# Attention: VectorE ends the mixer's norm of a sequence in the middle of a body, not at its end

### What does this kernel compute?

```python
def layernorm2d(x, w, b):                      # over tokens and features of a sequence
    m = jnp.mean(x, axis=(-2, -1), keepdims=True)
    v = jnp.mean((x - m) ** 2, axis=(-2, -1), keepdims=True)
    return (x - m) / jnp.sqrt(v + EPS) * w + b
...
f = jax.nn.gelu((y @ W1 + b1) @ W2 + b2, approximate=False)
h = layernorm2d(y + f, ln2_w, ln2_b)           # the mixer's norm of the change
...
x = _layernorm(h, axis=-1)                     # attention, 12 heads of 16
qkv = x @ qkv_w.T + qkv_b                      # q, k are then RMS-normed per head
w = softmax(einsum('bhnd,bhmd->bhnm', q, k) * scale)
h = h + einsum('bhnm,bhmd->bhnd', w, v) @ proj_w.T + proj_b
...
h = h + ffn(_layernorm(h, axis=-1))            # soft mixture of 32 experts
```

### Which lines change?

VectorE's `centre` and `scale` of sequence 4 + n are taken from behind the body and put into it, behind `keep_max(n, 1)` and ahead of `row_max(n, 2, 1)`. Nothing else changes: the same instructions on the same data, with the same waits, in bodies 0 to 3.

```diff
@@ -1203,6 +1203,9 @@
                     divide(n - 1)
                 row_max(n, 2, 0)
                 keep_max(n, 1)
+                if n < WIDE:
+                    centre(LAST, 1, n)
+                    scale(LAST, 1, n)
 
                 row_max(n, 2, 1)
                 if fill:
@@ -1293,9 +1296,6 @@
 
             for n in range(BATCH):
                 body(n)
-                if n < WIDE:
-                    centre(LAST, 1, n)
-                    scale(LAST, 1, n)
             divide(BATCH - 1)
             add(BATCH - 1)
             out_stats(BATCH - 1)
```

### What did one profiled run look like?

One profiled execution on the slowest core, in us unless ns is written; L12 is line 12 of the kernel. 1 busy time (PEld: TensorE's weight loads), 2 busy tenths in 40 slices (PEclk: granted clock), 3 DMA queues, 4 the chain that ended last, 5 costly groups with the idle time before them and its releaser, 6 DMA issues. The chain is left out here.

```text
span 542.5 us, 13583 instructions
## 1 busy us (share of the span) xinstructions
PE 514.5 (95%) x5421; PEld 422.2 (78%) x5421; DVE 315.8 (58%) x743; ACT 252.8 (47%) x823; POOL 103.1 (19%) x189
## 2 busy tenths in 40 slices
PE   6999999999999999999978899899989999999996
PEld 5888888965565566666867664588889999999985
DVE  3348679677767767755227866577723444434443
ACT  1244343456566567644347658757732322323220
POOL 6380000021042144041223760000100000000000
PEclk9999999999999999999989999899999999999999
DMA  6190000000000000000074000600059999899733
GB/s 246 29 316 3 2 0 1 2 1 1 1 1 2 1 1 1 2 2 1 1 306 160 2 2 2 234 1 2 1 221 408 314 359 383 319 325 310 196 53 123
DMA packets 20722, 58.80 MB, mean 108 GB/s; under 512 B 3042, under 2 KB 9796, under 8 KB 20548
## 3 DMA queue, kind: packets, MB, share of 16 engines
q1 hardware_dynamic: 14756, 49.47, 24.7%
q0 software_dynamic: 1056, 4.33, 4.2%
q10 hardware_dynamic: 4848, 4.13, 2.6%
HBM read 53.21 MB, written 4.33 MB: 106 GB/s over the span
## 5 line engine op out<-in xcount | busy, mean ns | idle before, releaser
L1152 DVE TENSOR_REDUCE qk<-banks 128x4 f32<-128x1024 f32 x48 | 58.8, 1225 | 39.5 <-PE banks L615 39.5
L2092 PE MATMUL banks<-slots_t,w 64*128 64x128 f32 x1344 | 80.7, 272 | 1.1 <-PEq L1323 1.1
L2092 PEld LDWEIGHTS banks<-slots_t,w 64*128 64x128 f32 x1344 | 79.1, 188 | 1.5 <-issue 1.3
L615 PE MATMUL banks<-qk_t 16*128 16x256 f32 x384 | 54.4, 400 | 2.6 <-DVE qk L1152 2.4
L622 PE MATMUL banks<-qk_t 17*128 17x256 f32 x384 | 54.4, 400 | 0.0
L615 PEld LDWEIGHTS banks<-qk_t 16*128 16x128 f32 x384 | 33.2, 184 | 20.3 <-issue 13.7
L2195 DVE TENSOR_REDUCE tokens<-banks 128x192 f32<-128x384 f32 x32 | 17.8, 557 | 47.2 <-PE banks L2123 47.2
L931 ACT ACTIVATE wk_t<-banks 128x512 f32<-128x512 f32 x48 | 26.1, 595 | 32.8 <-PE banks L622 32.8
L355 POOL TENSOR_TENSOR qk<-qk,att_rms 128x384 f32<-128x384 f32 x14 | 11.4, 837 | 150.6 <-ACT att_rms L903 150.6
L2165 ACT ACTIVATE yn_t<-banks,b_sb 128x128 f32<-128x128 f32 x64 | 18.3, 368 | 45.3 <-PE banks L2092 45.3
L2165 ACT ACTIVATE tokens<-banks,b_sb 128x128 f32<-128x128 f32 x64 | 18.3, 369 | 44.7 <-PE banks L2092 44.7
(11 more groups left out here) (251 smaller groups left out, 1128.6 us busy)
## 6 DMA issues: line engine op xcount, KB each, us to landing
w<-in_w SPq DMA_DIRECT2D x28, 768.0 KB, 10.6
w<-in_w2e SPq DMA_DIRECT2D x24, 384.0 KB, 11.9
yn_t<-in_w SPq DMA_DIRECT2D x4, 768.0 KB, 10.3
yn_t<-in_w2e SPq DMA_DIRECT2D x8, 384.0 KB, 12.5
rows_scratch<-tokens ACTq DMA_DIRECT2D x28, 96.0 KB, 7.5
yn_all<-rows_scratch POOLq DMA_DIRECT2D x7, 384.0 KB, 9.8
w<-in_w_slot SPq DMA_DIRECT2D x4, 576.0 KB, 8.9
w_slot<-in_w_slot SPq DMA_DIRECT2D x3, 576.0 KB, 5.7
```

The source lines that it names most:

```text
L615: last_best = nc.tensor.matmul(g.ps[MAXES[hh]][:, half * SEQ:(half + 1) * SEQ], g.qk_t[bn_ % 2][row:row + HDIM, bq, 0, half * P:(half + 1) ...
L1152: nc.vector.tensor_reduce(to, flat(MAXES[0], MAXES[1] + 1).rearrange("p (h t n) -> p h t n", h=2, n=SEQ), AX.X, ALU.max, negate=True).then ...
L2092: return nc.tensor.matmul(bank[:, j * P:(j + 1) * P], g.w1[n % BUFS][rows, first + j * P:first + (j + 1) * P], x, start=start, stop=stop, ...
```

### What were the times without the change?

| | |
|---|---|
| median of 3 runs | 542.5 us (541.16 to 544.23) |
| profiled execution, its own time | 544.31 us |
| span in the profile | 542.5 us |
| mean granted TensorE clock | 0.994 |
| TensorE matmul (PE) busy | 514.5 us, 95% |
| VectorE (DVE) busy | 315.8 us, 58% |
| ScalarE (ACT) busy | 252.8 us, 47% |
| GpSimd (POOL) busy | 103.1 us, 19% |

### What did the forecast say?

The prediction took the attention's bodies as bound by a loop between TensorE's scores and VectorE's reductions, with ScalarE close. Removing three late starts, with nothing charged, gave 542.5 - 2.5 = 540.0 us, range 538.6 to 541.9.

### What happened to the run time?

About level: a run takes 0.27% less time than it did.

| | before | after |
|---|---|---|
| median | 541.87 us (540.72 to 544.23, 20 runs) | 540.48 us (539.19 to 543.67, 20 runs) |
| ratio | | 0.9973, 95% interval 0.996 to 0.9986 |
| profiled execution: span, mean granted clock | 542.5 us, 0.994 | 538.9 us, 0.997 |
| PE busy, DVE busy | 514.5, 315.8 us | 512.8, 316.1 us |

The kernel is 0.27% faster, 1.4 to 1.5 us. Forecast was a gain of 2.5 us, 540.0 us, with "the same" as the likeliest outcome.

What follows compares the result with a forecast made beforehand.

Steps and rivals of the forecast that it cites:

- the same: Whole kernel: the outcome given chance 0.53, against 0.42 for faster, as the forecast gain of 0.46% lay near half a per cent.
- Where the attention was bound: Attention: a TensorE-VectorE loop binds; after bodies 1 to 3 the norm delays the next first reduction, TensorE waiting 2.4 us.
- The size in the attention: Bodies 1 to 3 take 58.85 us, three bodies without norm 56.31, so 2.54 us lie in three late starts.
- Body 0 gives nothing: Behind body 0's norm VectorE still waited 0.46 us for TensorE, so moving that pair gains nothing.
- The new place costs nothing: Inside the body VectorE idles 1.65 us before a reduction; the pair's 1.22 us fit, about 0.4 left, nothing charged.
- The way to a slower kernel: Attention: beside GpSimd the pair exceeds idle time by 0.8 us in four bodies, 3.2 us back, 543.2 us; slower 0.05.
- Later stages start from the attention's end and should shift with it: Behind the attention: later stages should come earlier with its end, carrying the 2.5 us gain to the kernel's end.

### Why was the prediction right in direction and too large in size?

The forecast was 542.5 - 2.5 = 540.0 us, and 540.48 us was measured, inside the stated range. That this is nearer than the gain was (2.5 against 1.4 us) is luck: the 542.5 us came from three runs, the median of 20 is 541.87 us, and these 0.6 us made up for more than half of the 1.1 us of gain that did not come.

**Where the attention was bound: right.** The prediction said that behind bodies 1 to 3 VectorE's norm of 1.22 us made the next body's first reduction late, so that TensorE waited. Before the change that reduction began with no idle time, and TensorE waited 2.4 us in all for reductions; after it VectorE idles 0.31 us ahead of it and TensorE waits 0.2 us. A second pair of the same operations at the bodies' ends cost its whole length, 1.05 us in each of bodies 1 to 3.

**The size in the attention: right.** It was forecast as 2.54 us from the difference between bodies with the norm and one without. From the first reduction of body 1 to that of body 4 the time fell from 58.85 to 56.40 us, 2.45 us. The three late reductions are the main cause of the gain.

**Body 0 gives nothing: right.** With the pair of body 0 alone moved, TensorE still waited 2.4 us, and from the first reduction of body 0 to that of body 4 passed 76.76 us, against 76.74 before.

**The new place costs nothing: right.** Of 1.65 us of idle time 0.40 are left, as estimated, and the reduction behind the pair comes no later. The way to a slower kernel, a pair stretched by 0.8 us beside GpSimd, did not happen: there the operations take 0.61 and 0.62 us, where they took 0.59 and 0.62.

**"Later stages start from the attention's end and should shift with it": the step that failed.** Where TensorE keeps its full clock they do: over all runs that list it, executions with a mean clock of 0.999 or more have a median span of 539.7 us before (67 executions) and 537.5 us after (15), 2.2 us less. But 19 of 86 executions before, and 28 of 43 after, were below 0.999, in the profiled ones by short stretches at 1.2 GHz in place of 2.4. All three profiles of the kernel after have one in the stage behind the attention: TensorE waits 2.34 us for ScalarE, and the two groups of matmuls behind the gap then take 1.78 and 1.92 us (in the first profile) instead of 1.06 each. Of two profiles of the kernel before, one has it there too (1.94 and 1.76 us), and in the other the same gap of 2.35 us is followed by full clock. The mean span lies 540.1 - 539.7 = 0.4 us above the full-clock median before, and 538.6 - 537.5 = 1.1 us after. The rise of 0.7 us is what is given back: 2.2 - 0.7 = 1.5 us, the difference of the mean spans; the medians differ by 1.4 to 1.6 us. That more executions are below 0.999 was measured twice with the two kernels side by side, 7 of 11 after against 4 of 34 before, and 9 of 12 against 8 of 29; by the same sum for each of the two alone, 0.9 and 0.7 us are given back. In the first measurement it was 12 of 20 after the change, where no clock is listed for the kernel before. The forecast counted the clock as unchanged; the profile of before showed that it is not constant (mean 0.994 in the profiled execution).

On this the Trainium skill, in "TensorE: Matmul & The Clock Gate", section "Part 1: The HAM clock gate", says that the gate's watch over TensorE runs free and is not restarted by a kernel, so that the same kernel meets it at different moments from run to run. The traces agree as far as they go: executions of one unchanged program, the kernel after, had mean clocks from 0.993 to 1.0, and TensorE's first rise to full clock came at 8.31, 8.32 and 9.08 us in its three profiles.

**Why half clock is more frequent after the change is not settled.** Two explanations were tried and neither holds: that the stage's position alone decides, and that it grows with the lead over the kernel before. With only three of the four pairs moved 9 of 12 executions were affected, where position promised few; with the kernel before made later by small operations of 0.46 us behind three bodies 10 of 12 were, where lead promised few. Longer stalls added to the changed kernel made the clock fall inside the attention itself (0.83 over the 10 us behind one) and so said nothing on the later stage. What does part the eleven kept traces is the time from TensorE's first rise to full clock, at 8.3 to 11.1 us, to the end of the gap: 336.9 to 337.7, 341.6, 343.7 and 348.3 us in the seven with half clock behind it, 338.5 to 339.6 in the four without. That is a pattern seen in traces, not a cause shown by a run. A kernel that fills the 2.3 us gap with matmuls was not tried.

### What carries over to other kernels?

Find the places where the engine that is usually ahead has no idle time before the operation that the bottleneck waits for, and move work from there into idle time of the same engine; what is gained is the lateness of that operation (0.8 us here), not the length of what is moved (1.2 us), and where the operation waited anyhow it is nothing. Compare a body with the work and one without it: that gave the size to 0.1 us. When a gain is below one per cent, look at the granted clock of every execution on both sides before comparing spans, since the share of executions with half clock may differ between the two kernels: here it hid 0.7 us of a gain of 2.2 us.

### What was not expected of the hardware?

A gap of 2.34 us in TensorE's work, with the engine at full clock before it, was followed by half clock in a trace of the kernel after, and one of 2.35 us by full clock in one trace of the kernel before (1.6 us between them) and by half clock in another, and the share of executions with a mean clock below 0.999 went from 22% (19 of 86) to 65% (28 of 43) with a change that touches no TensorE instruction. Two independent VectorE operations of 128x384 show 0.61 us each in the timeline, but start 0.53 us apart (146.21 and 146.74) and let the next one start at 147.26, so that the pair cost 1.05 us.
